# Fourier tables made on GpSimd and ScalarE during the input statistics, and tile statistics by whole-array operations

## What was changed

The table computation leaves `fourier_tables`, of which `image_scalars` remains, and goes into `x_stats`. There DVE makes the few scalars of `alpha` (two Sin and Sqrt results come from ACT) before its first strip, GpSimd the elementwise work (its scalar_tensor_tensor operations become two operations each), ACT the sines and the copies out of PSUM, PE the 16 matrix products; SP loads the two constant arrays `nsq` and `dft` (128 x 518 and 128 x 2048 float32) ahead of the first strip. `row_m` and `col_m` now live through the first three stages. The 256 aggregations give way to operations on whole arrays, of 256 to 1024 elements a partition.

```diff
+        with ExitStack() as tables:
+            row_m = tables.enter_context(nc.sbuf_tensor("row_m", [P, 2, 2, 2, W], FP16))
+            col_m = tables.enter_context(nc.sbuf_tensor("col_m", [P, 2, 2, 3, W], FP16))
+            with ExitStack() as tiles:
+                tile_scale = tiles.enter_context(nc.sbuf_tensor("tile_scale", [P, B, PAIRS * TC], FP32))
+                tile_bias = tiles.enter_context(nc.sbuf_tensor("tile_bias", [P, B, PAIRS * TC], FP32))
+                x_stats(nc, B, t, keep, tile_scale, tile_bias, row_m, col_m)
+                conv_phase(nc, B, t, keep, "l0", t["xr"], dram["x1"], (t["w0"],), COL_B0, tile_scale, tile_bias)
+            group_scalars(nc, B, keep, 0, dram["x1"], None)
+            conv16_phase(nc, B, t, keep, "l1", dram["x1"], dram["x2"], (t["w1"],), None)
+            group_scalars(nc, B, keep, 1, None, COL_B1)
+            fourier_phase(nc, B, t, keep, row_m, col_m, dram["x2"], dram["both"], dram["x3"])
...
+            sp.dma_start(nsq[:, :], t["nsq"]).then_inc(dft_in, 16)
+            sp.dma_start(dft[:, :, :, :], t["dft"]).then_inc(dft_in, 16)
...
+            alpha = keep["cols"][:, COL_ALPHA:COL_ALPHA + 1]
+            link(nc.vector.tensor_scalar(col(0), alpha, 1e-4, float(np.float32(2.0 - 1e-4)), ALU.max, ALU.min))
+            link(nc.vector.tensor_scalar(col(1), col(0), float(np.pi / 4), None, ALU.mult))
+            link(nc.vector.tensor_scalar(col(2), col(1), -1.0, float(np.pi / 2), ALU.mult, ALU.add))
+            link(nc.vector.tensor_scalar(col(3), col(0), float(np.pi / 2), None, ALU.mult))
+            dve.sem_inc(alpha_asked, 1)
+            dve.wait_ge(alpha_made, 1)
+            link(nc.vector.reciprocal(al[:, 8:10], al[:, 5:7]))
+            link(nc.vector.tensor_tensor(col(7), col(4), col(8), ALU.mult))
+            link(nc.vector.tensor_scalar(col(13), col(6), -1.0, None, ALU.mult))
+            link(nc.vector.tensor_tensor(col(10), col(6), col(13), ALU.max))
+            link(nc.vector.tensor_scalar(col(10), col(10), 1e-12, None, ALU.add))
+            dve.sem_inc(alpha_asked, 1)
+            dve.wait_ge(alpha_made, 2)
+            link(nc.vector.reciprocal(col(12), col(11)))
+            dve.sem_inc(alpha_done, 1)
...
-            for b in range(B):
-                for n in range(NTILE):
-                    ins = nc.vector.bn_aggr(tile_stats[:, b, n, :],
-                                            raw_stats[:, 2 * (b * PAIRS + n // TC):2 * (b * PAIRS + n // TC) + 2, n % TC, :])
-            link(ins)
-            mu, var = tile_stats[:, :, :, 0], tile_stats[:, :, :, 1]
+            entries = raw_stats[:, :, :, :].rearrange("p (n s) c (e v) -> p n s (c e) v", s=2, v=3)
+            part = float(TW * GS // 2)
+            mu, var = tile_mean[:, :, :], tile_var[:, :, :]
+            flat_mu, flat_var = (x.rearrange("p b n -> p (b n)") for x in (mu, var))
+            pairs = lambda x: x.rearrange("p n (c e) -> p (n c) e", e=2)
+            link(nc.vector.tensor_tensor(over[:, :, :], entries[:, :, 0, :, 1], entries[:, :, 1, :, 1], ALU.add))
+            link(nc.vector.reduce_sum(flat_mu, pairs(over[:, :, :]), axis=AX.X))
+            link(nc.vector.tensor_scalar(flat_mu, flat_mu, 0.25, None, ALU.mult))
+            centre = flat_mu.rearrange("p (n c) -> p n c", c=TC).unsqueeze(3).to_broadcast([P, B * PAIRS, TC, 2])
+            for s in range(2):
+                link(nc.vector.tensor_tensor(dev[:, :, s, :].rearrange("p n (c e) -> p n c e", e=2),
+                                             entries[:, :, s, :, 1].rearrange("p n (c e) -> p n c e", e=2), centre,
+                                             ALU.subtract))
+            flat_dev = dev[:, :, :, :].rearrange("p n s c -> p (n s c)")
+            link(nc.vector.tensor_tensor(flat_dev, flat_dev, flat_dev, ALU.mult))
+            link(nc.vector.scalar_tensor_tensor(flat_dev, raw_stats[:, :, :, :].rearrange("p n c (e v) -> p (n c e) v", v=3)[:, :, 2],
+                                                1.0 / part, flat_dev, ALU.mult, ALU.add))
+            link(nc.vector.tensor_tensor(over[:, :, :], dev[:, :, 0, :], dev[:, :, 1, :], ALU.add))
+            link(nc.vector.reduce_sum(flat_var, pairs(over[:, :, :]), axis=AX.X))
+            link(nc.vector.tensor_scalar(flat_var, flat_var, 0.25, None, ALU.mult))
...
+        @block.gpsimd
+        def _(pool):
+            link = Chain(pool, table)
+            pool.wait_ge(alpha_done, 1)
+            pool.wait_ge(dft_in, 32)
+            link(nc.gpsimd.tensor_scalar(ph[:, :], nsq[:, :], float(np.pi), None, ALU.mult))
+            link(nc.gpsimd.tensor_scalar(ph[:, 0:NPH - 2], ph[:, 0:NPH - 2], col(7), 1.0 / W, ALU.mult, ALU.mult))
+            link(nc.gpsimd.tensor_scalar(ph[:, NPH - 2:NPH], ph[:, NPH - 2:NPH], col(9), 1.0 / W, ALU.mult, ALU.mult))
+            link(nc.gpsimd.tensor_scalar(turns[:, :], ph[:, :], float(0.5 / np.pi), BIG, ALU.mult, ALU.add))
+            link(nc.gpsimd.tensor_scalar(turns[:, :], turns[:, :], BIG, None, ALU.subtract))
+            for part in (6.28125, float(2 * np.pi - 6.28125)):
+                link(nc.gpsimd.tensor_scalar(co[:, :], turns[:, :], -part, None, ALU.mult))
+                link(nc.gpsimd.tensor_tensor(ph[:, :], co[:, :], ph[:, :], ALU.add))
+            link(nc.gpsimd.tensor_scalar(ph[:, :], ph[:, :], 3.1415925, -3.1415925, ALU.min, ALU.max))
+            pool.sem_inc(phase_done, 1)
+            pool.wait_ge(sin_done, 2)
+            link(nc.gpsimd.tensor_tensor(co[:, :], co[:, :], co[:, :], ALU.mult))
+            link(nc.gpsimd.tensor_scalar(co[:, :], co[:, :], -2.0, 1.0, ALU.mult, ALU.add))
+            link(nc.gpsimd.tensor_scalar(c2[:, 0, :], co[:, NPH - 2:NPH], 1.0 / W, None, ALU.mult))
+            link(nc.gpsimd.tensor_scalar(c2[:, 1, :], si[:, NPH - 2:NPH], -1.0 / W, None, ALU.mult))
+            for v in range(2):
+                for kk in range(4):
+                    for im in range(2):
+                        link(nc.gpsimd.tensor_scalar(chirped[:, v, kk, im, :], dft[:, v, kk, :], c2[:, im, kk % 2:kk % 2 + 1],
+                                                     None, ALU.mult))
+            pool.sem_inc(rhs_done, 1)
+            link(nc.gpsimd.tensor_scalar(co[:, K2:K2 + 4], co[:, K2:K2 + 4], col(12), None, ALU.mult))
+            link(nc.gpsimd.tensor_scalar(si[:, K2:K2 + 4], si[:, K2:K2 + 4], col(12), None, ALU.mult))
+            pool.wait_ge(circ_moved, 2)
+            for v in range(2):
+                cr = co[:, v * W:(v + 1) * W].unsqueeze(1).to_broadcast([P, 2, W])
+                sr = si[:, v * W:(v + 1) * W].unsqueeze(1).to_broadcast([P, 2, W])
+                re, im = circ[:, v, :, 0, :], circ[:, v, :, 1, :]
+                link(nc.gpsimd.tensor_tensor(dd[:, v, :, 0, :], re, cr, ALU.mult))
+                link(nc.gpsimd.tensor_tensor(tmp[:, :, :], im, sr, ALU.mult))
+                link(nc.gpsimd.tensor_tensor(dd[:, v, :, 0, :], dd[:, v, :, 0, :], tmp[:, :, :], ALU.add))
+                link(nc.gpsimd.tensor_tensor(dd[:, v, :, 1, :], im, cr, ALU.mult))
+                link(nc.gpsimd.tensor_tensor(tmp[:, :, :], re, sr, ALU.mult))
+                link(nc.gpsimd.tensor_tensor(dd[:, v, :, 1, :], dd[:, v, :, 1, :], tmp[:, :, :], ALU.subtract))
+                for pc in range(2):
+                    cc, sc = co[:, K2 + 2 * v + pc:K2 + 2 * v + pc + 1], si[:, K2 + 2 * v + pc:K2 + 2 * v + pc + 1]
+                    o_re, o_im = ((col_f[:, pc, 1, :], col_f[:, pc, 2, :]) if v == 0 else
+                                  (row_f[:, pc, 0, :], row_f[:, pc, 1, :]))
+                    for out, a_part, b_part, op in ((o_re, 0, 1, ALU.add), (o_im, 1, 0, ALU.subtract)):
+                        link(nc.gpsimd.tensor_scalar(tmp[:, 0, :], dd[:, v, pc, b_part, :], sc, None, ALU.mult))
+                        link(nc.gpsimd.tensor_scalar(out, dd[:, v, pc, a_part, :], cc, None, ALU.mult))
+                        link(nc.gpsimd.tensor_tensor(out, out, tmp[:, 0, :], op))
+            link(nc.gpsimd.tensor_scalar(col_f[:, :, 0, :], col_f[:, :, 2, :], -1.0, None, ALU.mult))
+            for part, whole in ((row_m, row_f), (col_m, col_f)):
+                link(nc.gpsimd.tensor_scalar(whole[:, :, :, :], whole[:, :, :, :], UP, None, ALU.mult))
+                link(nc.gpsimd.tensor_copy(part[:, 0, :, :, :], whole[:, :, :, :]))
+                link(nc.gpsimd.tensor_tensor(part[:, 1, :, :, :], whole[:, :, :, :], part[:, 0, :, :, :], ALU.subtract))
...
+            pe.wait_ge(rhs_done, 1)
+            for v in range(2):
+                for pc in range(2):
+                    for kk in range(4):
+                        ins = nc.tensor.matmul(circ_ps[:, 2 * v + pc, :], dft[:, v, kk, pc * P:(pc + 1) * P],
+                                               chirped[:, v, kk, :, :].rearrange("p a w -> p (a w)"),
+                                               start=(kk == 0), stop=(kk == 3))
+            ins.then_inc(circ_done, 1)
...
+            act.wait_ge(alpha_asked, 1)
```

(108 more changed lines are left out.)

## The computation

```python
def _gn(v, G=16, eps=1e-5):
    g = v.reshape(B_, G, C_ // G, H_, W_)
    m = jnp.mean(g, axis=(2, 3, 4), keepdims=True)
    s = jnp.var(g, axis=(2, 3, 4), keepdims=True)
    return ((g - m) / jnp.sqrt(s + eps)).reshape(v.shape)

# layer 0, after _gn: each of the 4 x 4 spatial tiles has its own batch norm
mean = xr.mean(axis=(1, 3, 4), keepdims=True)
var = jnp.mean((xr - mean) ** 2, axis=(1, 3, 4), keepdims=True)
y = (xr - mean) * jax.lax.rsqrt(var + EPS) * g + b      # then PReLU, 3x3 convolution, bias
# layer 1: 3x3 convolution

# layer 2: fractional Fourier transform of every image, along rows and columns
def _frft_1d(x, a):
    a = jnp.clip(a, EPS_A, 2.0 - EPS_A)
    x = jnp.fft.ifftshift(x, axes=-1)
    alpha, tan_a2, sin_a = a * PI / 2.0, jnp.tan(a * PI / 4.0), jnp.sin(a * PI / 2.0)
    n = jnp.arange(N, dtype=jnp.float32) - N // 2
    c1 = jnp.exp(-1j * PI * n ** 2 * tan_a2 / N)
    c2 = jnp.exp(-1j * PI * n ** 2 / (N * sin_a))
    y = jnp.fft.ifft(jnp.fft.fft(x * c1, axis=-1) * c2, axis=-1)
    y = y * c1 / jnp.sqrt(jnp.abs(sin_a) + 1e-12)
    return jnp.fft.fftshift(y, axes=-1)
out = einsum(w, concatenate([abs(Y), angle(Y) / PI]))   # layer 2's output, Y = transform of both axes
# layer 3: convolutions, batch norm, gelu and a bilinear grid sample
```

## The kernel as it stood

| | before |
|---|---|
| time, median of 3 runs | 11187.13 us (11186.31 to 11187.41) |
| profiled execution | 11190.34 us, span 11188.2 us |
| PE busy | 9206.5 us (82%) |
| DVE busy | 9461.2 us (85%) |
| ACT busy | 7809.1 us (70%) |
| POOL (GpSimd) busy | 4962.5 us (44%) |
| DMA queues' share of 16 engines | 65.9%, 226 GB/s over the span |

### Its profile

How to read it: one execution, slowest core, us unless ns; L and a number is a source line. 1 busy time by engine, 2 the same in 40 slices (tenths; PEclk the granted TensorE clock), 3 DMA queues, 4 the chain that set the end, 5 groups by cost and what they waited for, 6 DMA issues and landing times. The chain is left out here.

```text
span 11188.2 us, 143599 instructions
## 1 busy us (share of the span) xinstructions
PE 9206.5 (82%) x47174; PEld 3900.1 (35%) x47174; DVE 9461.2 (85%) x10783; ACT 7809.1 (70%) x5262; POOL 4962.5 (44%) x1540
## 2 busy tenths in 40 slices
PE   0499996888869999999999999996688876666666
PEld 0133332444424444444444444442344432222222
DVE  9777777999957888888888888885799988888888
ACT  0477776999847777777777777773699975555555
POOL 0377774444412222222222222220344449999998
PEclk9999998999989999999999999997899997777777
DMA  9566665666624666666666666666566668777776
GB/s 376 217 229 230 230 230 188 242 243 239 231 63 116 209 207 209 209 209 209 208 209 209 209 209 210 209 210 231 217 241 244 239 229 286 273 272 274 275 273 229
DMA packets 776600, 2528.62 MB, mean 226 GB/s; under 512 B 62064, under 2 KB 464880, under 8 KB 596208
## 3 DMA queue, kind: packets, MB, share of 16 engines
q1 hardware_dynamic: 776560, 2528.15, 65.9%
HBM read 1579.99 MB, written 947.91 MB: 226 GB/s over the span
## 5 line engine op out<-in xcount | busy, mean ns | idle before, releaser
L1336 PE MATMUL ft_psb<-ft_col_m,ft_zh 128*128 128x512 f16 x8192 | 2436.5, 379 | 0.0
L748 POOL TENSOR_TENSOR l_up_lo<-l_exact,l_up_hi 128x2304 f16<-128x2304 f32 x256 | 1129.4, 4412 | 1744.2 <-ACT l_exact L736 1744.2
L1064 PE MATMUL sp_ps<-sp_h,sp_woff 128*128 128x512 f32 x2048 | 1229.8, 756 | 746.0 <-DVE sp_res L1120 737.1
L1394 POOL CAST ft_xh<-ft_raw 128x2048 f16<-128x2048 f32 x128 | 241.9, 1890 | 3537.5 <-DVE ft_raw L1491 3537.5
L775 PE MATMUL l_ps<-l_up_hi,l_w_hi 128*64 128x512 f16 x3072 | 1192.1, 388 | 446.8 <-DVE l_down_lo L846 445.5
L1336 PE MATMUL ft_psb<-ft_col_m,ft_zl 128*128 128x512 f16 x4096 | 1552.4, 379 | 0.0
L522 PE MATMUL l_ps<-l_pad,l_wt 128*64 128x512 f32 x6144 | 1321.6, 593 | 37.8 <-POOL l_pad L423 37.8
L736 ACT ACTIVATE l_up_hi<-l_raw,l_n_bias,l_n_scale 96x2304 f16<-96x2304 f32 (+1 forms) x512 | 1182.0, 2309 | 196.0 <-DMA l_raw<-x_dram 120.6
L1325 PE MATMUL ft_psa<-ft_row_m,ft_xh 128*128 128x512 f16 x4096 | 1223.5, 380 | 81.9 <-POOL ft_xl L1396 42.5
L1485 DVE SCALAR_TENSOR_TENSOR ft_zl<-ft_psa,ft_zh 128x1024 f16<-128x1024 f32 x512 | 624.2, 1219 | 690.1 <-ACT ft_zh L1406 690.1
L775 PE MATMUL l_ps<-l_down_hi,l_w_hi 128*64 128x512 f16 x3072 | 1192.8, 388 | 0.0
(11 more groups left out here) (262 smaller groups left out, 20887.1 us busy)
## 6 DMA issues: line engine op xcount, KB each, us to landing
l_raw<-x_dram SPq DMA_DIRECT2D x256, 1280.0 KB, 7.3
x_dram<-l_res SPq DMA_DIRECT2D x256, 1024.0 KB, 4.8
ft_pair<-both_dram SPq DMA_DIRECT2D x256, 1024.0 KB, 7.8
l_raw<-in_xr SPq DMA_DIRECT2D x128, 1280.0 KB, 7.2
xs_raw<-in_xr SPq DMA_DIRECT2D x128, 1024.0 KB, 4.8
ft_raw<-x_dram SPq DMA_DIRECT2D x512, 256.0 KB, 8.3
both_dram<-ft_mg SPq DMA_DIRECT2D x512, 256.0 KB, 7.1
both_dram<-ft_an SPq DMA_DIRECT2D x512, 256.0 KB, 3.3
```

The costliest lines, as they stand in the source:

```text
L748: nc.gpsimd.tensor_tensor(inside(up_lo[k][:, :]), exact[k % 2][:, :, :], inside(up_hi[k][:, :]), ALU.subtract).then_inc(lo_done, 1)
L1064: ins = nc.tensor.matmul(ps[:, half, a, j, :], woff[:, a, :], hb[k][:, at:at + 512], start=True, stop=True)
L1336: ins = nc.tensor.matmul(ps_b[:, i % 2, pc, :], z[i][:, wc, im * W + pc * P:im * W + (pc + 1) * P], col_m[:, half, wc, 1 - im:3 - im, :].r ...
L1394: nc.gpsimd.tensor_copy(xh[k][:, :, :, :], raw[k][:, :, :, :]).then_inc(xh_ready, 1)
```

## Expected

The prediction took both changed places as serial, so savings at a stage's edge come off the end, with DVE pacing the input statistics: 11187 - 56.5 - 11 + 3.2 + 3, or 11126 us, range 11114 to 11143.

## On the chip

New time over old: 0.994, so faster.

| | before | after |
|---|---|---|
| time, median | 11187.27 us (4 runs, 11186.31 to 11188.66) | 11119.37 us (4 runs, 11117.33 to 11121.33) |
| ratio to before | | 0.994, 95% interval 0.9928 to 0.9953 |
| profiled execution | 11190.34 us, span 11188.2 us | 11121.33 us, span 11119.5 us |

The kernel is 67.9 us shorter. One of the 19 executions of the kernel before that ran beside the last two experiments took 24112.05 us at a granted clock of 0.392, and is left out of the median given there. From the page of the profile after: the busy times of the engines, and their busy tenths in 40 slices of the span.

A forecast was written before the change was run, and what follows sets the result against it.

The forecast's parts named there:

- The head of the Fourier stage: Start of the Fourier stage: tables and image scalars cost 66.8 us, about 10.3 us stays, saving about 56.5 us.
- The tile statistics: End of the input statistics: ten array operations of about 7.6 us replace aggregations of 18.57 us, saving 11 us.
- The later first strip: Start of the input statistics: loading nsq and dft first brings the first strip some 3.2 us later; DVE keeps that.
- the scalars of alpha: Start of the input statistics: these DVE scalars fit into the wait for the first strip.
- The mis-sized term: waits on GpSimd: Strips of the input statistics: the small copy after each may at times wait for GpSimd, 3 us allowed in all.
- GpSimd's work itself: Input statistics: an estimated 60 to 90 us of small GpSimd operations, hidden in the 360 us of strips.
- bn_stats would keep its 2.47 us: Strips of the input statistics: four bn_stats beside a running GpSimd operation were expected not to stretch from 2.47 us.
- The rival that did not come true: Strips: GpSimd delays DVE some 75 us, giving about 11198 us; chances 0.03 within 0.2%, 0.01 slower, none for it alone.

The follow-up runs named there:

- the last two experiments: The changed kernel with 79 idle DVE operations at the end of image_scalars, 11181.4 us; and the kernel before, unedited, 11185.76 us.

## Looking back

### Why the prediction was right, and which terms were off

**The main cause.** The prediction was 11126 us with a range of 11114 to 11143; the kernel took 11119.4 us, down from 11187.3. The gain comes from work taken out of the serial head of the Fourier stage: from the first operation on the group statistics of the second convolution to the first load of the Fourier stage it was 70.4 us and is 13.0 us, 57.4 us less. With the tables moved and the old aggregations kept, the kernel took 11131.05 us, against 11185.74 us of the kernel before beside it. The same work on GpSimd, ScalarE and TensorE runs from 8 to 114 us, beside strips that last 363 us and that only DVE and DMA work on. With 57.4 us of idle DVE work put in place of what had been taken out of the head, the changed kernel took 11181.4 us, beside 11186.3 of the kernel before.

**The head of the Fourier stage.** The saving was put at 56.5 us and measured 57.4. What stays was counted nearly right: DVE waits 1.41 us for the small identity matrix, which no longer queues behind two other loads (6.25 us idle before), then 1.4 us of products, 3.78 us of TensorE and 1.4 us of copies.

**The tile statistics.** Ten operations on whole arrays in place of 256 aggregations were to save 11 us, by the rate of a 512-element operation, and saved 10.4: 18.6 us became 8.2 us. The strided reads cost a little more than the rate used (0.82 or 0.84 us and not 0.69 for 512 elements). With this part alone the kernel took 11174.1 us beside 11185.7.

**The later first strip.** The two constant arrays loaded ahead of the first strip were to delay it by 3.2 us; the delay was 2.95 (10.41 less 7.46 us). DVE paces the strips, so it keeps that delay; the scalars of alpha were done at 6.3 us, inside the wait for the first strip.

**The mis-sized term: waits on GpSimd.** For waits of the small copy after each strip 3 us were allowed; the strips became 6.5 us longer. GpSimd's work itself had been put at 60 to 90 us, an estimate without a row behind it, and measured 80.3. The prediction was right that bn_stats would keep its 2.47 us and that the copy might wait. What it missed is the length of single GpSimd operations: two of the last ones, 4.08 and 3.09 us long, held one copy each, which took 3.65 and 3.05 us in place of 0.18. That is 6.3 us of the 8.1 us by which all copies were longer. With the copy written as a reduction over one element, still 0.18 us long, no copy waited and the strips took 356.6 us again instead of 363.2. So it is the form of the DVE instruction that waits. How long it waits is less regular: nine copies waited for the end of the GpSimd operation in flight, three were let go 0.42 us before it, and one ran in the middle of a GpSimd operation of 2.77 us without a wait. Which copies are caught is a matter of timing: with the delay put back, which changes nothing in this stage, the strips took 364.4 us. The Trainium skill, "Advanced Engine Details and Errata", section "VectorE Performance Modes", says that GpSimd shares VectorE's second SBUF port, so that GpSimd instructions and two-port VectorE instructions block each other. "VectorE: DVE Perf Modes" of the Trainium skill, in its perf-mode tier table, gives tensor_reduce only a program of one element a cycle. With this the trace agrees in the main: for 256 float32 elements and with GpSimd idle tensor_scalar took 0.29 us and the reduction 0.42 us, and beside GpSimd copies of the first form waited and those of the second did not. That the port is the reason is the Trainium skill's statement; the runs show only which form waits, and the copy that began at 100.38 us and did not wait stays unexplained.

**The step that was missing.** The sum took every stage behind the change as rigid. By the traces the steps above make 58.3 us, and the measured gain is 67.9. In the profiles the rest lies mostly in two later stages whose instructions the diff leaves as they were. The last convolution took 1326.6 us in the kernel before and 1322.2 us in the changed one; with the 57 us put back as idle DVE work it took 1326.2 us. Over seven profiles (the kernel before twice, the changed one and four variants) the length grew with the start, from 1322.1 us at 7799 us to 1326.6 us at 7869 us. This speaks for the start, or what stands in front of the stage, and against a property of the changed program; but it rests on one profile with the delay, and why is open. The Fourier stage took 5.4 us less in the changed kernel's profile, but the unchanged kernel profiled a second time took 4.7 us less as well: that is within scatter.

**How much of the hit was luck.** The terms that were forecast came to 61.3 us less and measured 58.3 less, 3.0 us too much, nearly all of it from the waits. The 9.6 us in later stages were not forecast. The two errors have opposite signs, and this made the sum come within 7 us. Either alone would still have left the time inside the range.

**The rival that did not come true** was that GpSimd holds up DVE for as long as it runs, some 75 us. GpSimd was busy for 80.3 us more in this stage, and the strips became 6.5 us longer: of a strip's 2.8 us only the 0.18 us of the copy can be caught.

### What to carry to other kernels

Work that depends on inputs alone and stands in a serial head is worth its whole length when it goes under an earlier stage whose pace another engine sets; subtract what its loads delay there. Beside GpSimd look at the longest single GpSimd operation and at which small DVE instructions have a form that waits for it: here the cure was a different instruction of the same length. In this kernel of 11 ms a sum of steps was good to some 10 us, since stages whose instructions did not change shifted by several us between profiles.

### What had not been expected of the hardware

- On GpSimd a tensor_scalar with one operation took more than twice as long as one with two. Rows of the timeline of the changed kernel, 518 float32 elements each, the first with a multiplication only and the second with a multiplication and an addition:

```profile
8.14 1.52 POOL L290 TENSOR_SCALAR xs_ph<-xs_nsq 128x518 f32<-128x518 f32 x1 [7.70 <-DMA xs_dft<-in_dft]
...
10.91 0.64 POOL L293 TENSOR_SCALAR xs_turns<-xs_ph 128x518 f32<-128x518 f32 x1
```

  The 4.08 us operation that held the copy longest is of the one-operation kind (1536 elements). No kernel with a second, neutral operation was run.
- TensorE's granted clock fell to half (from 2.4 to 1.2 GHz) at 59 us and stayed there until 435 us in the changed kernel, after 16.87 us of matrix products between 40 and 57 us and with TensorE idle from 57 to 382 us. In the kernel before, where TensorE had nothing to do until 383 us, it was granted in full. The 376 us at half clock take 0.017 off the mean over the span, which fell from 0.938 to 0.923. Stretches from start to end in us, their length, the busy time of each engine with its instructions, the granted clock, the DMA share and GB/s, first after and then before:

```profile
0.00:59.00 59.00, 16.87 (x32) 7.08 (x32) 46.85 (x96) 7.54 (x10) 28.67 (x37) 1.00 0.95 373
60.00:375.00 315.00, 0.00 (x0) 0.00 (x0) 291.88 (x555) 0.09 (x1) 50.80 (x43) 0.50 0.95 360
382.00:434.00 52.00, 5.93 (x18) 3.05 (x20) 26.03 (x45) 19.57 (x26) 11.41 (x3) 0.50 0.26 105
```

```profile
60.00:375.00 315.00, 0.00 (x0) 0.00 (x0) 291.92 (x697) 0.00 (x0) 0.00 (x0) 1.00 0.93 355
```

  It cost nothing that the profiles show. The first long run of matrix products starts at 430.51 us, and from the end of the tile statistics to the end of the first convolution it took 1387.5 us after (381.89 to 1769.37) and 1388.4 us before (382.82 to 1771.21).
- A stage of 1.3 ms, whose instructions the change leaves as they were, took 1322.1 to 1323.0 us in the three profiles in which it started at 7813 us or earlier, and 1325.4 to 1326.6 us in the four in which it started at 7857 us or later.
